# Row maxima of the first unit taken slot by slot and added into the operand rows

**Profile.** One profiled execution on the slowest core, in us unless ns is written; L12 is line 12 of the kernel. 1 busy time (PEld: TensorE's weight loads), 2 busy tenths in 40 slices (PEclk: granted clock), 3 DMA queues, 4 the chain that ended last, 5 costly groups with the idle time before them and its releaser, 6 DMA issues.

```text
span 224.1 us, 3927 instructions; the slowest of 8 cores (220.3 to 224.1 us)
## 1 busy us (share of the span) xinstructions
PE 194.3 (87%) x1364; PEld 138.7 (62%) x1364; DVE 164.7 (73%) x450; ACT 111.2 (50%) x232; POOL 38.5 (17%) x43
## 2 busy tenths in 40 slices
PE   1867599997789999979989999999999999977754
PEld 0755475476556766646767777666867777845531
DVE  4697930369995996386899997624788779999773
ACT  3456458730688228665652345845542432542341
POOL 7427844670000000020000100000000010110100
PEclk9999755566799999999999999999999999999996
DMA  6999999469320002260100000001000000000001
GB/s 121 278 306 315 234 228 236 135 136 271 116 72 3 0 0 79 53 136 8 44 0 1 0 9 0 1 3 28 21 0 3 1 0 4 0 0 23 3 23 47
DMA packets 10139, 16.46 MB, mean 73 GB/s; under 512 B 2024, under 2 KB 7560, under 8 KB 9864
## 3 DMA queue, kind: packets, MB, share of 16 engines
q1 hardware_dynamic: 8856, 14.64, 23.8%
q10 hardware_dynamic: 1264, 1.57, 3.0%
HBM read 12.44 MB, written 2.88 MB: 68 GB/s over the span
## 4 chain that ended last, share of the span: by engine, by line
PE 49%; DVE 28%; issue 8%; DMA 5%; SPq 5%; ACT 3%; POOL 1%; POOLq 0%; ACTq 0%; DVEq 0%
PE GU L1281 14%; DVE mneg L861 9%; PE Y L1301 8%; PE OD L1232 7%; SPq L523 4%; DVE taken L893 3%; PE S L1208 3%; DMA proj<-in_w_proj 2%; PE GU L1289 2%; DVE work L954 2%; PE GU L1313 2%; DMA taken<-od_sb 2%; PE Y L1130 2%; PE S L1244 1%; DVE work L938 1%
## 5 line engine op out<-in xcount | busy, mean ns | idle before, releaser
L1281 PE MATMUL GU<-wgu_h,yT_split 128*128 128x512 f32 (+1 forms) x144 | 52.8, 416 | 0.3
L1301 PE MATMUL Y<-wd,work 128*128 128x256 f32 x136 | 35.1, 384 | 0.1
L861 DVE TENSOR_REDUCE mneg<-S 128x4 f32<-128x1024 f32 x27 | 32.2, 1219 | 2.0 <-PE S L1178 1.7
L644 ACT ACTIVATE E<-S 128x1024 f32<-128x1024 f32 x30 | 29.7, 1025 | 7.8 <-PE S L1208 4.8
L1281 PEld LDWEIGHTS GU<-wgu_h,yT_split 128*128 128x128 f32 x144 | 27.4, 194 | 9.7 <-issue 2.4
L1281 PE MATMUL GU<-wgu_l,yT_split 128*128 128x512 f32 (+1 forms) x72 | 28.0, 389 | 0.0
L1301 PEld LDWEIGHTS Y<-wd,work 128*128 128x128 f32 x136 | 23.9, 190 | 4.1 <-issue 0.8
L681 ACT ACTIVATE work<-GU 128x256 f32<-128x256 f32 (+1 forms) x36 | 13.4, 373 | 23.9 <-PE GU L1281 23.9
L938 DVE SCALAR_TENSOR_TENSOR work<-work,GU 128x256 f32<-128x256 f32 (+1 forms) x36 | 14.5, 402 | 12.6 <-ACT work L681 12.4
L690 ACT COPY work<-GU 128x256 f32<-128x256 f32 (+1 forms) x36 | 13.0, 361 | 21.5 <-PE GU L1289 21.2
L568 POOL TENSOR_TENSOR wgu_l<-late,wgu_h 128x1024 fp32r<-128x1024 f32 (+1 forms) x9 | 20.0, 2243 | 9.8 <-ACT wgu_h L604 9.7
(11 more groups left out here) (206 smaller groups left out, 328.5 us busy)
## 6 DMA issues: line engine op xcount, KB each, us to landing
late<-in_w_gu SPq DMA_DIRECT2D x8, 512.0 KB, 7.0
wd<-in_w_d SPq DMA_DIRECT2D x1, 2176.0 KB, 13.0
aug<-rows SPq DMA_DIRECT2D x8, 192.0 KB
late<-in_w SPq DMA_DIRECT2D x1, 1408.0 KB, 8.0
rows<-xs SPq DMA_DIRECT2D x4, 256.0 KB, 5.2
aug<-rows ACTq DMA_DIRECT2D x4, 192.0 KB
taken<-od_sb SPq DMA_DIRECT2D x24, 32.0 KB, 1.9
late<-in_w SPq DMA_DIRECT2D x1, 640.0 KB, 5.8
```

What stands on the lines that cost most here:

```text
L644: act.activation(E[m % 2][:, g0:g0 + 2, :, :].rearrange("p a b c -> p a (b c)"), score_buffer(u, "X", k)[:, :, :], ACT.Exp, scale=float(DH ...
L861: dve.tensor_reduce(dst, score_buffer(u, "H", k)[:, :, :].rearrange("p v (c l) -> p v c l", c=2), AX.X, ALU.max, negate=True).then_inc(s1_ ...
L1281: ins = pe.matmul(GU[m % 2][:, 0:width], b[:, c, :], a[:, at:at + width], start=(i == 0), stop=(i == len(parts) - 1))
L1301: ins = pe.matmul(Y[:, 0:L], hT[m % 3][:, i * P:(i + 1) * P], wd[:, e, :], start=(e == 0), stop=(e == NX - 1))
```

**Starting point.**

- timed runs: 226.03 us (224.99 to 226.25)
- profiled execution: 226.05 us, span of the slowest core 224.1 us
- spans of the 8 cores: 220.3 to 224.1 us
- PE busy: 194.3 us (87% of the span)
- DVE busy: 164.7 us (73%)
- ACT busy: 111.2 us (50%)
- POOL busy: 38.5 us (17%)

**Task.**

```python
def reference(x, ctx_2048, ...):
    # x: (64, 64, 256), ctx_2048: (64, 64, 256)
    x = x + _L0_xattn_ref(_layernorm(x), ctx_2048, ctx_2048, L0_xattn_gamma)
    x = x + _L0_ffn_ref(_layernorm(x), gate_w, expert_bias, w_gate, w_up, w_down, sw_gate, sw_up, sw_down)
    x = x + _L1_xattn_ref(_layernorm(x), ctx_2048, ctx_2048, W_q, W_k, W_v, W_o)
    x = x + _L1_ffn_ref(_layernorm(x), w1, w2, w3)      # quantised, three products
    return x

def _L0_xattn_ref(q, k, v, gamma):                      # the part that the change touches
    # 8 heads of 8 channels; scores over positions, 256 x 256 for each head
    qk = einsum('bhdq,bhdl->bhql', qh, kh) * scale
    sm = softmax(qk, axis=-1)                           # needs the maximum of each row
    ret = einsum('bhql,bhdl->bhdq', sm, vh)
    return gamma * ret.reshape(B, Dv, Lq)

def _L0_ffn_ref(...):
    # one shared expert and 16 routed ones (top 4), silu(x @ wg.T) * (x @ wu.T) @ wd.T
```

**Change tried.** In unit 0 the maxima are no longer collected over all four slots. After the second reduction of each slot, VectorE splits the maxima of this slot into its own zeroed quarter of `work`, at columns 24 and 25 of each group of 32. TensorE turns the quarter to rows 24 and 25 of each group of 32 rows, and VectorE adds the result, 128 x 256, into the slot's query operand, so that stage X reads 26 rows and needs no second product. The tiles `head_of`, `pick` and `mT_0` go. Each pair of products of stage X waits for its own slot's addition. The lists of all engines are new; for TensorE, `0X0` now comes ahead of `0H4` and `0H6`, and of the 24 products on ones that unit 0 had between its steps (`0W0` to `0W23`) 5 are left, as are 7 of the 14 of unit 3. One more wait is added for ScalarE in the last part (`hb_ready` of two units before, ahead of its squares). Other units compute as before.

```diff
     "PE": """
-    0K0 0W0 0W1 0O0 0O1 0H0 0C2 0H2 1C2 0H4 0H6 1K0 0W2 0W3 0W4 0W5 0M0 0W6 0X0 0W7 0W8 0W9 0W10 0X2 0V0 0X4 0V1
-    0X6 0W11 0V2 1H0 0V3 1H2 0W12 0G0 0W13 2K0 0W14 1H4 0W15 0W16 0W17 0W18 0W19 0W20 1H6 0W21 0R1 0R3 1M0 2H0
-    0E0 0E1 1X0 0T0 0W22 0W23 0S0 0T1 1X2 1V0 0E2 1X4 0E3 0T2 0Z0 2H2 0Z1 0E4 2H4 0T3 0Z2 0E5 2H6 0Z3 0T4 1V1
...
+    0O1 0O0 0K0 0H0 0C2 0H2 0W0 0W1 0M0 0W2 0M1 0X0 0H4 1C2 0H6 0V0 0X2 0M2 0M3 0X4 0V1 0X6 0V2 1H0 0V3 1H2 0G0
+    1K0 2K0 1H4 1H6 0R1 0R3 2H0 1M0 0W3 0E0 0W4 0E1 0T0 1X0 0E2 0S0 1X2 1V0 0T1 0T2 1X4 0E3 1V1 2H2 0Z0 0E4 0Z1
+    2H4 0T3 0Z2 0Z3 2H6 1V2 0T4 0E5 1X6 0E6 2M0 0T5 1V3 0E7 0T6 0Z4 2X0 0E8 0Z5 2X2 0T7 0Z6 2V0 2X4 0Z7 0T8 2V1
+    2X6 0Z8 2V2 1R1 2V3 1R3 0C3 1E0 0C4 1E1 1T0 3H0 1Z0 1E2 0C6 2C2 1T1 0C7 1T2 1E3 1Z1 3H2 1E4 1T3 1Z2 3H4 1E5
...

-        head_of = sb("head_of", [P, 4])
         work = sb("work", [P, 9 * L])
         th, g1, h = ([work[:, (2 * j + i) * L:(2 * j + i + 1) * L] for i in range(2)] for j in range(3))
         hT = [work[:, (6 + i) * L:(7 + i) * L] for i in range(3)]
-        mhl_0 = h[0].rearrange("p (c g m) -> p c g m", c=2, g=4)
+
+
+        mhl_0 = [work[:, s * L:(s + 1) * L].rearrange("p (c g m) -> p c g m", c=2, g=4) for s in range(4)]
         yT_split = sb("yT_split", [P, 4, 2, P], F32R)
         yT_h, yT_l = ([yT_split[:, 2 * i + j, :, :] for i in range(2)] for j in range(2))
-        pick = yT_split[:, 2:4, :, :].rearrange("p a c n -> p (a c) n")
-        mT_0 = yT_split[:, 0, :, :].rearrange("p c n -> p (c n)")
...
-        pick_ready = sig("pick_ready")
+        max_zeroed = sig("max_zeroed")
...
+        mhl0_ready = sig("mhl0_ready", 4)
+        mt0_ready = sig("mt0_ready", 4)
+        mt0_copied = sig("mt0_copied", 4)
...
                 if k in (16, 28):
                     half = int(k == 28)
                     piece = slice(half * HC, (half + 1) * HC)
+                    if u >= 2:
+                        act.wait_ge(hb_ready.sem, hb_ready.at(u - 2, 1))
                     act.wait_ge(hc_ready.sem, hc_ready.at(u, half))
...
                 if k == 5:
-                    dve.wait_ge(pool_constants.sem, IDENT_READY)
-                    dve.memset(mhl_0[:, :, :, :], 0.0)
-                    chain.done(dve.tensor_reduce(head_of[:, :], ident[:, :]
-                                                 .rearrange("p (g a j s) -> p s a g j", g=4, a=4, j=2)[:, :, 0, :, :],
-                                                 AX.XY, ALU.add))
-                    dve.tensor_copy(pick[:, :, :], head_of[:, :].unsqueeze(2).to_broadcast([P, 4, P]))\
-                       .then_inc(pick_ready.sem, 1)
+                    dve.memset(work[:, 0:4 * L], 0.0).then_inc(max_zeroed.sem, 1)
...
             def head_slot(u, k):
                 s, g0 = k // 2, 2 * (k % 2)
-                if k == 0 and u > 0:
-                    dve.wait_ge(mhl_ready.sem, mhl_ready.at(u - 1))
+                if k == 0 and u == 1:
+                    dve.wait_ge(mhl0_ready.sem, mhl0_ready.at(0, 3))
+                if k == 0 and u > 1:
+                    dve.wait_ge(mhl_ready.sem, mhl_ready.at(u - 2))
                 dve.wait_ge(s1_ready.sem, s1_ready.at(u, k))
                 dst = mneg[:, :, :].rearrange("p c (g s) -> p g c s", g=4)[:, g0:g0 + 2, :, s]
                 dve.tensor_reduce(dst, score_buffer(u, "H", k)[:, :, :].rearrange("p v (c l) -> p v c l", c=2),
                                   AX.X, ALU.max, negate=True).then_inc(s1_read.sem, 1)
-                if k == 7:
+                if u == 0 and k % 2 == 1:
                     dve.wait_ge(s1_read.sem, s1_read.at(u, k))
-                    if u == 0:
-                        maxima = mneg[:, :, :].rearrange("p c (g s) -> p c g s", g=4)
-                        high, low = (mhl_0[:, :, :, 4 * i:4 * i + 4] for i in range(2))
-                    else:
-                        if u > 1:
-                            dve.wait_ge(mt_ready.sem, mt_ready.at(u - 1))
-                        maxima, high, low = mneg[:, :, :], mhl[:, :, 0, :], mhl[:, :, 1, :]
+                    if k == 1:
+                        dve.wait_ge(max_zeroed.sem, 1)
+                    maxima = mneg[:, :, :].rearrange("p c (g s) -> p c g s", g=4)[:, :, :, s]
+                    high, low = (mhl_0[s][:, :, :, 24 + i] for i in range(2))
                     chain.done(dve.tensor_copy(high.bitcast(F32R), maxima))
-                    dve.tensor_tensor(low.bitcast(F32R), maxima, high, ALU.subtract).then_inc(mhl_ready.sem, 1)
+                    dve.tensor_tensor(low.bitcast(F32R), maxima, high, ALU.subtract).then_inc(mhl0_ready.sem, 1)
+                if u > 0 and k == 7:
+                    dve.wait_ge(s1_read.sem, s1_read.at(u, k))
+                    if u > 1:
+                        dve.wait_ge(mt_ready.sem, mt_ready.at(u - 2))
+                    chain.done(dve.tensor_copy(mhl[:, :, 0, :].bitcast(F32R), mneg[:, :, :]))
+                    dve.tensor_tensor(mhl[:, :, 1, :].bitcast(F32R), mneg[:, :, :], mhl[:, :, 0, :], ALU.subtract)\
+                        .then_inc(mhl_ready.sem, 1)
 
             def maxima(u, k):
-                dve.wait_ge(mt_ready.sem, mt_ready.at(u))
+                if u == 0:
+
+                    dve.wait_ge(mt0_ready.sem, mt0_ready.at(0, k))
+                    dve.tensor_tensor(qaug[0][:, k, :], qaug[0][:, k, :].bitcast(F32),
+                                      score_buffer(0, "M", k)[:, 0, 0:L], ALU.add).then_inc(mt0_copied.sem, 1)
+                    return
+                dve.wait_ge(mt_ready.sem, mt_ready.at(u - 1))
                 if u > 1:
                     dve.wait_ge(max_in.sem, max_in.at(u - 2, 1))
-                if u == 0:
-                    ins = dve.tensor_copy(mT_0, score_buffer(u, "M", k)[:, 0, 0:L])
-                else:
-                    ins = dve.tensor_copy(mT[:, :], score_buffer(u, "M", k)[0:32, 0, 0:L])
-                ins.then_inc(mt_copied.sem, 1)
+                dve.tensor_copy(mT[:, :], score_buffer(u, "M", k)[0:32, 0, 0:L]).then_inc(mt_copied.sem, 1)
 
             def heads_end(u, k):
                 if u == 0:
@@ -1182,41 +1185,34 @@
 
             def maxima(u, k):
                 dst = score_turn(u, "M", k)
-                pe.wait_ge(mhl_ready.sem, mhl_ready.at(u))
+                if u == 0:
+                    pe.wait_ge(mhl0_ready.sem, mhl0_ready.at(0, k))
+                    for c in range(2):
+                        ins = pe.transpose(dst[:, 0, c * P:(c + 1) * P],
+                                           mhl_0[k][:, c, :, :].rearrange("p a b -> p (a b)"), ident[:, :])
+                    ins.then_inc(mt0_ready.sem, 1)
+                    return
+                pe.wait_ge(mhl_ready.sem, mhl_ready.at(u - 1))
                 for c in range(2):
-                    if u == 0:
-                        ins = pe.transpose(dst[:, 0, c * P:(c + 1) * P],
-                                           mhl_0[:, c, :, :].rearrange("p a b -> p (a b)"), ident[:, :])
-                    else:
-                        ins = pe.transpose(dst[0:32, 0, c * P:(c + 1) * P],
-                                           mhl[:, c, :, :].rearrange("p a b -> p (a b)"), ident[:, :])
+                    ins = pe.transpose(dst[0:32, 0, c * P:(c + 1) * P],
+                                       mhl[:, c, :, :].rearrange("p a b -> p (a b)"), ident[:, :])
                 ins.then_inc(mt_ready.sem, 1)
 
             def transposed_scores(u, k):
                 s = k // 2
                 dst = [score_turn(u, "X", k + i) for i in range(2)]
-                if k == 0 and u == 0:
-                    pe.wait_ge(mt_copied.sem, mt_copied.at(0))
-                    pe.wait_ge(pick_ready.sem, 1)
+                if u == 0:
+                    pe.wait_ge(mt0_copied.sem, mt0_copied.at(0, s))
                 if k == 0 and u > 0:
                     pe.wait_ge(max_in.sem, max_in.at(u - 1, 1))
                 for c in range(2):
                     for i in range(2):
                         for v in range(2):
-                            at = 64 * i + 32 * v
-                            r = slice(at, at + (24 if u == 0 else 26))
+                            r = slice(64 * i + 32 * v, 64 * i + 32 * v + 26)
                             ins = pe.matmul(dst[i][:, v, c * L:(c + 1) * L], kaug[u % 2][r, s, c * P:(c + 1) * P],
-                                            qaug[u % 2][r, s, :], start=True, stop=(u > 0))
-                        if c == 1 and u > 0:
+                                            qaug[u % 2][r, s, :], start=True, stop=True)
+                        if c == 1:
                             ins.then_inc(s2_ready.sem, 1)
-                    if u == 0:
-                        for i in range(2):
-                            for v in range(2):
-                                r = slice(64 * i + 32 * v, 64 * i + 32 * v + 8)
-                                ins = pe.matmul(dst[i][:, v, c * L:(c + 1) * L], pick[r, s, :], mT_0[r, :],
```

(51 more changed lines are left out.)

**Outcome.** Run time went up by 2.0%.

The changed kernel takes 230.89 us (median of 4 runs, 230.19 to 231.78) against 226.14 us of the kernel before (224.99 to 226.25). The ratio is 1.0205, with a 95% interval from 1.0166 to 1.0245: it is slower by about 4.7 us. All times here are medians of every run of a kernel, while the ratios leave out the runs that fell into the chip's slower state. The profiled execution took 231.78 us.

A forecast was written before the change was run, and what follows sets the result against it. Unit 0's first attention, running nearly alone, was taken to bound the start, and nearly full TensorE what follows. Products 1.7 us plus overlap 3.5 less VectorE's 2 gave 3.2 us saved: 223.0 us predicted, range 218.8 to 226.8.

The forecast's parts named there:

- three more splits and three more additions: VectorE in unit 0's first attention: three more splits and copies of some 0.4 to 0.9 us per slot, costing about 2 us.
- Removed products: Unit 0's score stage: dropping the products with pick saves TensorE 0.4 us per slot, about 1.7 us at the low clock.
- Overlap: Unit 0's first attention: slot 0's exponentials start while slots 2 and 3 are still being reduced, gaining 3.5 us.
- the 7 us: Estimated forward move of unit 0's first exponentials, mostly lost to three shared buffers, reductions waiting for exponentials and added VectorE work.
- Nearly all of that should reach the end: Behind unit 0 TensorE is close to full with the same work, so nearly all of about 3 us reaches the end.
- The other side: Clock stays low past 55 us or lists fit units 1 to 3 worse; about 229 us; slower by over 0.5%: 0.17.

**Why the prediction was wrong.**

**The main cause.** The kernel is slower mainly because the small instructions that split the maxima wait for GpSimd. In the kernel before they ran once, as a run of GpSimd's subtractions of the expert weights ended at 26.9 us. The change runs them four times, and three of the times fall into such subtractions of 2.35 us. Four casts and four subtractions on 8 elements took 8.4 us instead of 1.4, on the chain that ended last. When only the maxima were kept in PSUM instead of SBUF (and three products on ones wrote to another bank), they took 0.17 us each and the kernel 225.92 us instead of 230.89, level with the 226.36 of the kernel before beside it. These 5.0 us are more than the 4.7 by which the change was slower, since the change also has a gain at the beginning and a second loss at the end.

**What the instructions wait for.** In the changed kernel a subtraction on 8 elements with both inputs in SBUF took 2.26 us and ended at 22.75 us, GpSimd's at 22.72; with one input in PSUM it took 0.17 beside a working GpSimd. The cast, with its one input in SBUF, took 1.85 us and with it in PSUM 0.17. The page "SBUF — State Buffer", section "SBUF: two separate sides", of the Trainium skill calls the port pair that VectorE and GpSimd share an exclusive lock, held for a whole instruction, and names as its takers VectorE instructions in a two-port mode or, against a GpSimd instruction that reads SBUF, with two inputs in SBUF. The traces agree for the subtraction; that the cast ran in a two-port mode is not shown by them. The section "Who interferes with whom" of the same page of the Trainium skill adds that the order of issue decides who blocks. The trace agrees here too. In the run with the maxima in PSUM, the residual addition began 0.17 us behind GpSimd's instruction on one core and took 2.46 us, and began 0.12 us ahead of it on another and took 0.48.

**The step that failed first.** The prediction put three more splits and three more additions at about 2 us of VectorE, which fits the lengths that they have when GpSimd is idle. The additions took 0.41 us each, as assumed. The splits took 8.4 us, 8.0 more than the 0.5 us of the kernel before. The trace before had the warning:

```profile
18.73 8.18 POOL L568 TENSOR_TENSOR wgu_l<-late,wgu_h 128x512 fp32r<-128x512 f32 x4
```

```profile
26.67 0.29 DVE L872 CAST work<-mneg 128x32 fp32r<-128x32 f32 x1
26.99 0.19 DVE L873 TENSOR_TENSOR work<-mneg,work 128x32 fp32r<-128x32 f32 x1
```

GpSimd was busy from 18.73 to 26.91 us with four subtractions in a row. The old cast began in the last 0.24 us of them and took 0.29 us, where the same cast took 0.18 in units 1 to 3.

**Removed products: right.** The second product of each pair in the score stage of unit 0 was put at 0.4 us for a slot. A slot took 1.23 us before (38.10 to 39.33) and 0.80 after. That the four slots' 0.4 us were all on the path is not shown: from 30 to 42 us TensorE was busy for 12.00 us before and for 9.27 after.

**Overlap: right in kind.** The first exponential was to start early and most of the 7 us was to be lost again. It started 5.8 us earlier (30.15 to 24.32), and with the maxima in PSUM at 20.7. There unit 0's attention ended 5.7 us earlier than before (43.1 against 48.8 for its residual addition), where 3 were forecast. In the changed kernel it ended only 0.2 us earlier, 48.6. The 3.5 us that the prediction gave to the overlap were not measured by themselves.

**"Nearly all of that should reach the end": wrong.** Even with the splits free of waits, 5.7 us at unit 0's residual addition were 3.5 at the first expert, 3.7 at the last expert addition and 1.2 at the end. The first 2.0 us go into the same wait: the residual addition has both tensor inputs in SBUF and meets GpSimd's last subtraction (2.46 us against 0.48), which ends at 52.9 us in the changed kernel and ended at 48.5 before, in the slowest core of each. Whether that counts at the end is open. The one core that escaped this wait began its experts 1.8 us sooner and had lost it again at the last expert addition; ScalarE had waited 2.3 us there for the weights of the second feed-forward part, whose transfer follows GpSimd's last subtraction. The last 2.5 us go after the last expert addition, where the clock of TensorE fell in six of the eight cores.

**The other side: named, and a part of it.** The prediction's way to a slower kernel was the clock, at the beginning, after 19 products on ones fewer, or a new order that fits units 1 to 3 worse. The clock was indeed lower at the first experts, 0.78 to 0.88 from 60 to 75 us against 0.89 to 1.00 before, but from the first expert product to the last expert addition the median core took only 0.6 us more. The order and the clock cost mostly at the end, where the change leaves out seven products on ones that the prediction did not count. The kernel before with the new order behind its first expert took 229.43 us, 3 us more (0.8 to 4.2 by the interval): it was no slower up to the last expert addition and slower behind it. In the changed kernel the stretch from the last expert addition to the end took 27.8 us in the four cores with the clock at 1.00 and 28.6 to 30.8 us in the four where it fell; 35 products on ones instead of 7 there kept it at 1.00 from 197 to 214 us in all eight and the kernel took 228.81 us, 2.1 us less. With the maxima in PSUM as well it took 224.86 us. Since the time is that of the slowest of eight cores, a fall of the clock in one of them is enough. Why it falls in some cores and not in others stays open. So does why the old order, put back behind the first expert of the changed kernel, made it 233.09 us and not less; from 95 to 110 us its clock was 0.77 to 0.89.

**What to carry to other kernels.**

Before a VectorE instruction is moved or repeated, look at what GpSimd does at its new time: an instruction on 8 elements cost up to 2.3 us there, for the rest of a GpSimd instruction, and one input in PSUM freed it. Cutting the GpSimd instruction in four left no split longer than 0.71 us, but the kernel was not faster for it (232.48 us). And a time saved at the beginning must be followed to the end core by core: here 5.7 us became 1.2, and which cores paid was read from the granted clock in the last stretch. Follow also the transfers that wait for an instruction that moves: here GpSimd's last subtraction came about 3 us later, and with it weights that ScalarE needed next.

**What was not expected of the hardware.**

- Two VectorE instructions in a row can each lose to GpSimd. The cast waited out one subtraction (1.85 us) and, although VectorE's next instruction began 0.03 us later, that one waited out the next (2.26 us). GpSimd's two, 4.64 us back to back, left no turn between.
- Work that came 2.7 us earlier did not make the kernel faster (232.48 us against 230.89): with GpSimd's subtractions in quarters, two cores had the clock at 0.50 through all of 60 to 75 us and ended at 230.6 and 228.4 us, the others between 220.6 and 227.4.
- In the changed kernel the slow core is a different one in each run. The cores of its four runs lie between 222.5 and 230.0 us, and the slowest was core 2, core 7, core 4 and core 1.
